# A kernel for an adaLN block with attention: the order of SyncE's transfers, and three places of the last batch

## The chip, the cores and the metric

The program runs on one core of a Trainium2 chip. The metric is the device time in microseconds of one execution. The engines are TensorE (PE, products; PEld its weight loads), VectorE (DVE), ScalarE (ACT), GpSimd (POOL) and SyncE (SP), which here issues nearly all transfers. Each engine works through its own instructions in the order they are written and waits only where a semaphore wait stands.

## The reference, cut to what matters

Eight batches (B = 8) of 512 tokens with 128 features. The attention has 16 heads of 8 features, and its weights are a rational function of the logits instead of an exponential.

```python
x = L0_attn_x
mod = (_silu(L0_c) @ L0_wmod).reshape(L0_c.shape[0], 6, 1, -1)
sa, ca, ga, sb, cb, gb = (mod[:, 0], mod[:, 1], mod[:, 2], mod[:, 3], mod[:, 4], mod[:, 5])
ga = (2 * (ga >= 0) - 1) * jnp.maximum(jnp.abs(ga), 0.25)
gb = (2 * (gb >= 0) - 1) * jnp.maximum(jnp.abs(gb), 0.25)
h = _layernorm(x, axis=-1) * (1 + ca) + sa
x = x + ga * _L0_attn_ref(h, L0_attn_w_qkv, L0_attn_w_out, L0_attn_b_out)   # 16 heads of 8
h = _layernorm(x, axis=-1) * (1 + cb) + sb
x = x + gb * _L0_ffn_ref(h, ...)               # 128 -> 512 -> 512 -> 128, weights +1 and -1, relu
...
def _stablemax3_s(x):
    pos = 1.0 + x * (1.0 + 0.5 * x * (1.0 + x / 3.0))
    neg = 1.0 / (1.0 - x * (1.0 - 0.5 * x * (1.0 - x / 3.0)))
    return jnp.where(x >= 0, pos, neg)
def stablemax3(logits, axis=-1):
    logits = logits - jnp.max(logits, axis=axis, keepdims=True)
    s = _stablemax3_s(logits)
    return s / jnp.sum(s, axis=axis, keepdims=True)
```

## The kernel before

**Steps.** All five engines walk the same count of steps s. Batch b has the steps s = 16 b + n with n from 0 to 15; the count begins one batch early (b = -1) and ends two batches late (b = 8 and 9), since the parts of a batch are spread over several. One step handles one group, a sixteenth of a batch's attention: two heads, all queries and half of the keys. Four groups in a row belong to the same four heads, a quad, and a batch has four quads.

**One step, by engine.** TensorE (`pe_step`): the score products Z (L466) of the group of the next step, the logits into SA (L481) of the group seven steps ahead (AHEAD), of which only the maxima are wanted, the product of the weights with V into OP (L498), which runs five steps behind (AV_BEHIND), and between them the pieces of a list of other products ("misc"), at the places "a", "c" and "d". ScalarE (`act_step`): the square of Z (L537) twice, the evictions of misc products at their places, den_sq (L609) and den_inv (L612) at the steps that AT gives, then prob (L548) of the group two steps behind. VectorE (`dve_step`): the cubic (L710) twice and the maxima (L719) twice, and at every fourth step the work that turns a quad's maxima into rows (L729, L733, L739, whose result is the tile mp). GpSimd (`pool_step`): the square of cub (L836), and the smaller work of the normalisations and gates.

**The list of misc products.** MISC[b] gives name, batch offset and places. x1 is the output projection and first residual, h2T the transposed second normalisation, l0_0 to l0_3 and l1_0 to l1_3 the four blocks of the two hidden layers, y the last layer and second residual. An entry ("l1_3", -2, [(5, "d", 4)]) in MISC[8] is the block l1_3 of batch 6, made in four chunks in step 5 at place "d"; ScalarE evicts a product at the same step and place as its last chunk. On ScalarE the place "c" stands ahead of take_numerators, den_sq, den_inv and prob, and "d" behind them.

**The way from the attention to x1.** When a quad has its four steps through OP, ScalarE copies OP to OT (L599, in the first step of a quad, n = 0, 4, 8 or 12). One step later SyncE issues four transfers that gather numerators and denominators from OT into nd (L969). When the fourth quad of a batch is gathered, which is issued in step 5 of the next batch, ScalarE inverts the denominators (den_sq then den_inv), GpSimd (VectorE in batch 8) multiplies num by den in step 7 (att), and x1 stands in step 8 on TensorE. For the first quad of a batch the gather also waits until x1 of the batch before is made, since it writes the tile that x1 reads.

**SyncE's order.** `sp_step` issues, in this order within a step: loads of gates and input (step 0), the writes of the split q and k to memory (step 3, `write_parts`), the gather of nd (steps 1, 5, 9, 13), eight transfers that put the maxima mp as rows into QH (the same steps, L981), the reads of q and k parts for the quad that begins its logits two steps on (steps 2, 6, 10, 14, `read_parts`), and the output. The rows from mp are needed by the first scores of their quad, two steps later.

Of the kernel before, what the change touches and what calls it, by code (L numbers as in the profile page):

```python
# [15 lines left out]
B = 8  # L16
# [3 lines left out]
HD = D // H  # L20
QUAD = 4
NQ = H // QUAD
TB = S // P
# [30 lines left out]
AV_BEHIND = 5  # L54
# [35 lines left out]
]  # L90

MISC[B] = [
# [12 lines left out]
MAIN_AT = {"xbg": 6, "wog": 5, "den_sq": 6, "den_inv": 6, "att": 7, "st2": 9, "mv2": 10, "rs2": 11, "x1n": 11,  # L105
           "w2g": 8, "st1": 6, "mv1": 7, "rs1": 9, "xn": 10}
AT = {b: MAIN_AT for b in range(FIRST, B)}
AT[B - 1] = MAIN_AT | {"w2g": 4, "st2": 8, "mv2": 8, "rs2": 9, "x1n": 9}
AT[B] = MAIN_AT | {"den_sq": 5, "den_inv": 5, "w2g": 2, "st2": 8, "mv2": 8, "rs2": 9, "x1n": 9}
AT[B + 1] = MAIN_AT | {"w2g": 0}  # L110
TAIL = ("att", "x1n")

# [1 line left out]
def live(beta):  # L114
    return 0 <= beta < B
# [14 lines left out]
def adaln_block(nc, x, w_qkv, w_out, b_out, k0, k1, k2, s0, s1, s2, c, wmod, out):  # L130
# [7 lines left out]
    with ExitStack() as ctx:  # L138
        def sb(name, shape, dt=F32):
            return ctx.enter_context(nc.sbuf_tensor(name, shape, dt))  # L140

        def sem(name):
            return ctx.enter_context(nc.semaphore(name))
# [19 lines left out]
        OT = sb("OT", [P, 2, S])  # L163
        nd = sb("nd", [P, 2, S])
# [9 lines left out]
        x1 = sb("x1", [P, TB, D])  # L174
        x1k = sb("x1k", [P, TB, D])
        x1n = sb("x1n", [P, TB, D])
# [16 lines left out]
        st2 = sb("st2", [P, TB, 6])  # L193
        mv2 = sb("mv2", [P, TB, 2])
        rs2 = sb("rs2", [P, TB])
# [71 lines left out]
        s_ot = sem("s_ot")  # L267
        s_gat = [sem(f"s_gat{g}") for g in range(2)]
# [3 lines left out]
        s_made = {m[0]: sem("made_" + m[0]) for m in MAIN}  # L272
# [21 lines left out]
        def need(eng, s, n):  # L294
            if n > 0:
                eng.wait_ge(s, n)
# [40 lines left out]
        def write_parts(eng, name, beta):  # L337
            src, dst, places = (SQ, parts_q, PLACES_Q) if name == "q" else (SK, parts_k, PLACES_K)
            for a in range(PARTS):
                if a == 0:  # L340
                    eng.wait_ge(s_hi, 2 * beta + "qk".index(name) + 1)
                elif beta == 0:
                    eng.wait_ge(s_taken[name], 1)
                else:
                    eng.wait_ge(s_lo, 2 * (beta - 1) + "qk".index(name) + 1)
                for place in places[a]:
                    to = dst[:, :, :, place].rearrange("g e d r s -> (g e d) r s")
                    eng.dma_start(to, src[:, a, :].bitcast(F32)).then_inc(s_parts[name], 16)

        def read_parts(eng, to, of, g, s_done):  # L350
            for e in range(2):
                eng.dma_start(to[ROWS * e:ROWS * e + R_PROD, 2 * g:2 * g + 2, :].bitcast(F32),
                              of[g, e].rearrange("d c r s -> (d c) (r s)")).then_inc(s_done[g], 16)
# [578 lines left out]
        def sp_step(sp, s):  # L932
            b, n = s // H, s % H

            if n == 0 and live(b - 1):
                if b == 1:
                    sp.wait_ge(s_gw, 16)
                need(sp, s_xbg, b - 1)
                sp.dma_start(gA[:, :], gate_rows[b - 1:b, 0:2 * D].partition_broadcast(P)).then_inc(s_gA, 16)
                sp.wait_ge(s_taken["x1"], b - 1) if b > 1 else None  # L940
                sp.dma_start(xb[:, :, :], x_t[:, (b - 1) * TB:b * TB, :]).then_inc(s_xb, 16)
            if n == 0 and live(b - 2):
                need(sp, s_w2g, b - 2)
                sp.dma_start(gB[:, :], gate_rows[b - 2:b - 1, 2 * D:3 * D].partition_broadcast(P)).then_inc(s_gB, 16)
            if n == 0 and live(b + 2):
                sp.wait_ge(s_xn, b + 2)
                sp.dma_start(xa[:, :, :], x_t[:, (b + 2) * TB:(b + 3) * TB, :]).then_inc(s_xa, 16)

            if n == 3 and live(b + 1):
                beta = b + 1  # L950
                need(sp, s_qk[NQ - 1], beta * LOADS * 16)
                need(sp, s_qh[NQ - 1], beta * 2 * 16)
                write_parts(sp, "q", beta)
                if beta > 0:
                    write_parts(sp, "k", beta)

            if b == FIRST and n == 9:
                sp.wait_ge(s_gate, 6)
                sp.dma_start(gate_rows, g_row).then_inc(s_gw, 16)

            quad, tb = (s - 1 - AV_BEHIND) // QUAD, (s - 1 - AV_BEHIND) % QUAD
            if 0 <= quad < B * NQ and tb == TB - 1:
                beta, g = quad // NQ, quad % NQ
                sp.wait_ge(s_ot, quad + 1)
                if g == 0:
                    need(sp, s_made["x1"], beta)
                for j in range(QUAD):
                    r = 32 * g + HD * j
                    sp.dma_start(nd[r:r + HD, :, :], OT[32 * j:32 * j + 2 * HD, quad % 2, :]).then_inc(s_gat[quad % 2], 16)  # L969

            if (s + AHEAD - 4) % QUAD == 0 and 0 <= s + AHEAD - 4 < GROUPS:
                quad = (s + AHEAD - 4) // QUAD
                g = quad % NQ
                sp.wait_ge(s_mp, quad + 1)
                need(sp, s_z, 8 * (quad - NQ + 1))
                rows_g = QH[:, 2 * g:2 * g + 2, :].rearrange("p r (t k i) -> p r t k i", t=TB, k=P // 32)
                for a in range(PARTS):
                    r = R_MAX + a
                    for k in range(P // 32):
                        of = 32 * k + QUAD * TB * a  # L980
                        sp.dma_start(rows_g[r:r + ROWS + 1:ROWS, :, :, k, :].bitcast(F32), mp[of:of + QUAD * TB, quad % 2, :])\  # L981
                            .then_inc(s_mrow[g], 16)

            if (s + AHEAD + LEAD) % QUAD == 0 and 0 <= s + AHEAD + LEAD < GROUPS:
                quad = (s + AHEAD + LEAD) // QUAD
                beta, g = quad // NQ, quad % NQ
                need(sp, s_z, 8 * (quad - NQ + 1))
                if g == 0:
                    sp.wait_ge(s_parts["q"], (beta + 1) * 4 * 16)
                if quad == 0:  # L990
                    sp.wait_ge(s_one, 3)
                read_parts(sp, QL, parts_q, g, s_qk)
                if quad > 0:
                    if quad == 1 or g == 0:
                        sp.wait_ge(s_parts["k"], (beta + 1) * 4 * 16)
                    read_parts(sp, KH, parts_k, g, s_qk)
                read_parts(sp, QH, parts_q, g, s_qh)
                if quad == 0:
                    sp.wait_ge(s_con, 2)
                    for e in range(2):  # L1000
                        r = ROWS * e + R_CON
                        sp.dma_start(QH[r:r + 2, :, :].bitcast(F32), const_q).then_inc(s_rows, 16)

            for name, off, pieces in MISC[b]:
                if name == "y" and live(b + off) and pieces[-1][0] + 1 == n:
                    sp.wait_ge(s_taken["y"], b + off + 1)
                    sp.dma_start(out_t[:, (b + off) * TB:(b + off + 1) * TB, :], y[:, :, :]).then_inc(s_out, 16)

        @block.sync
        def _(sp):  # L1010
            sp_setup(sp)
            steps(lambda s: sp_step(sp, s))
            sp.wait_ge(s_out, 16 * B)
# [24 lines left out]
```

## Time and profile before

| what | value |
|---|---|
| time, median of 3 runs | 745.12 us (742.36 to 745.38) |
| the profiled execution | 745.38 us, its span 743.5 us |
| TensorE busy | 643.4 us (87%) |
| VectorE busy | 632.2 us (85%) |
| ScalarE busy | 598.5 us (81%) |
| GpSimd busy | 596.2 us (80%) |
| mean granted clock of TensorE | 0.913 of full speed |
| chain of waits that ended last | PE 47%, DVE 23%, ACT 16%, issue 12%, DMA 2% |

The span runs from the first to the last instruction, and the execution's own time is 1.9 us longer. The page's shares are means over the start (to about 120 us, where TensorE's clock is at half), the steady batches, and an end of some 80 us in which the last attention drains and the last two feed-forward parts run with little beside them. The timelines give one engine's instructions in order of time, with the idle time ahead of one and what ended it in brackets.

### The profile page before, as it was taken

Reading aid. Unit: us, or ns where it says so; the run is one execution under the profiler, and the core shown is the slowest. Engines: PE = TensorE matmul, PEld = TensorE weight load, DVE = VectorE, ACT = ScalarE, POOL = GpSimd, SP = SyncE. Lnnn points to the kernel's source line nnn. Section 1 sums busy time; section 2 is a strip of 40 time slices with the busy share of each in tenths; the row PEclk is TensorE's granted clock in tenths of the full one; section 3 lists DMA queues with packets and bytes.
Section 4 is the critical chain, followed back from the end, with each engine's and each line's share of the span. In section 5 each row is a group of like instructions: output and inputs, shape, how many; then the busy total and the mean of one; then the engine's idle time right before and its main releaser. Section 6 shows DMA issues by size and latency. Waiting matters only on the chain.

```text
span 743.5 us, 9627 instructions
## 1 busy us (share of the span) xinstructions
PE 643.4 (87%) x2993; PEld 247.0 (33%) x2993; DVE 632.2 (85%) x778; ACT 598.5 (81%) x555; POOL 596.2 (80%) x404
## 2 busy tenths in 40 slices
PE   5466887776889999899989898999999999987987
PEld 3122222223222343233422352334323443342354
DVE  6889998997999999999999999999999999964110
ACT  2037687987899989998999899998999899979731
POOL 7229787897979998899889997999889887986610
PEclk9555557977799999999999999999999999999999
DMA  4424113140134113331224013411332131001000
GB/s 136 155 58 156 44 51 86 54 161 9 50 90 162 46 50 104 115 101 52 74 73 163 19 50 104 164 47 49 89 132 83 51 90 50 9 10 35 26 19 14
DMA packets 43670, 56.36 MB, mean 76 GB/s; under 512 B 11436, under 2 KB 27076, under 8 KB 43620
## 3 DMA queue, kind: packets, MB, share of 16 engines
q1 hardware_dynamic: 42948, 54.44, 24.4%
q10 hardware_dynamic: 672, 1.31, 0.5%
q8 instruction: 24, 0.39, 0.2%
q14 instruction: 26, 0.21, 0.1%
HBM read 32.06 MB, written 18.89 MB: 69 GB/s over the span
## 4 chain that ended last, share of the span: by engine, by line
PE 47%; DVE 23%; ACT 16%; issue 12%; DMA 2%; SPq 0%; ACTq 0%; POOL 0%; DVEq 0%; POOLq 0%
DVE mx L719 10%; PE OP L498 10%; PE MB L423 10%; DVE cub L710 9%; PE SA L481 7%; PE Z L466 7%; ACT sq L537 7%; ACT prob L548 5%; PE MB L433 4%; PE SA L423 2%; ACT hid L591 2%; PE MB L404 1%; PE MB L398 1%; PE MB L405 1%; DVE st L767 1%
## 5 line engine op out<-in xcount | busy, mean ns | idle before, releaser
L836 POOL TENSOR_TENSOR cub<-cub 128x2048 f32<-128x2048 f32 x128 | 460.5, 3602 | 72.9 <-DVE cub L710 72.0
L537 ACT ACTIVATE sq<-Z,shift 128x1024 f32<-128x1024 f32 x256 | 281.7, 1119 | 81.5 <-PE Z L466 80.3
L710 DVE SCALAR_TENSOR_TENSOR cub<-sq,Z 128x1024 f32<-128x1024 f32 x256 | 309.4, 1210 | 25.8 <-ACT sq L537 25.4
L719 DVE TENSOR_REDUCE mx<-SA 128x2 f32<-128x1024 f32 x248 | 301.6, 1216 | 29.9 <-PE SA L481 26.7
L548 ACT ACTIVATE prob<-cub 128x2048 f32<-128x2048 f32 x128 | 245.0, 1916 | 0.0
L481 PE MATMUL SA<-KH,QL 64*128 64x512 f32 x496 | 130.9, 524 | 46.4 <-DVE mx L719 38.1
L466 PE MATMUL Z<-QH,KH 64*128 64x512 f32 x512 | 138.2, 536 | 19.1 <-DVE cub L710 15.6
L498 PE MATMUL OP<-prob,Vq 128*16 128x512 f32 x1024 | 147.9, 654 | 0.4 <-ACT OT L599 0.4
L466 PEld LDWEIGHTS Z<-QH,KH 64*128 64x128 f32 x512 | 52.0, 199 | 209.0 <-DVE cub L710 124.0
L423 PE MATMUL MB<-hid,W 128*128 128x512 f32 x216 | 119.5, 641 | 0.3 <-ACT hid L591 0.3
L481 PEld LDWEIGHTS SA<-KH,QL 64*128 64x128 f32 x496 | 51.4, 204 | 135.8 <-DVE mx L719 104.2
L591 ACT ACTIVATE hid<-MB,sv 128x512 f32<-128x512 f32 x57 | 39.6, 694 | 4.2 <-PE MB L423 2.7
L423 PEld LDWEIGHTS MB<-hid,W 128*128 128x128 f32 x216 | 32.8, 188 | 29.7 <-issue 28.2
L416 PE MATMUL MB<-h2T,W 128*128 128x512 f32 x60 | 33.6, 642 | 9.7 <-ACT hid L591 7.9
L498 PEld LDWEIGHTS OP<-prob,Vq 128*16 128x16 f32 x1024 | 17.3, 95 | 40.4 <-issue 34.1
L433 PE MATMUL MB<-W2G,hid 128*128 128x128 f32 x192 | 28.0, 289 | 0.0
L433 PEld LDWEIGHTS MB<-W2G,hid 128*128 128x128 f32 x192 | 23.6, 193 | 5.8 <-issue 5.8
L806 POOL TENSOR_TENSOR rs<-mv,eps 128x4 f32<-128x4 f32 x16 | 3.3, 204 | 21.6 <-DVE mv L773 13.7
L599 ACT ACTIVATE OT<-OP 128x512 f32<-128x512 f32 x32 | 19.1, 598 | 1.7 <-PE OP L498 1.7
L423 PE MATMUL SA<-hid,W 128*128 128x512 f32 x40 | 17.8, 596 | 0.9 <-ACT hid L591 0.9
L808 POOL TENSOR_TENSOR rs<-rs,half 128x4 f32<-128x4 f32 x16 | 16.3, 1017 | 1.3
L395 PE MATMUL MB<-hT,wq 128*128 128x512 f32 x16 | 10.7, 754 | 7.2 <-ACT hT L559 7.2
(124 smaller groups left out, 417.0 us busy)
## 6 DMA issues: line engine op xcount, KB each, us to landing
parts_q<-SQ SPq DMA_DIRECT2D x32, 256.0 KB, 2.5
QL<-parts_q SPq DMA_DIRECT2D x64, 128.0 KB, 2.5
QH<-parts_q SPq DMA_DIRECT2D x64, 128.0 KB, 2.8
KH<-parts_k SPq DMA_DIRECT2D x62, 128.0 KB, 2.7
parts_k<-SK SPq DMA_DIRECT2D x28, 256.0 KB, 2.7
QH<-mp SPq DMA_DIRECT2D x256, 2.0 KB
nd<-OT SPq DMA_DIRECT2D x128, 32.0 KB
xa<-L_attn_x SPq DMA_DIRECT2D x8, 256.0 KB, 3.5
```

Of the source, the lines that this page charges most:

```text
L416: mm = nc.tensor.matmul(bank, W0[:, m * P:(m + 1) * P], h2T[:, :], start=True, stop=True)
L423: mm = nc.tensor.matmul(bank, W1[:, kc, m * P:(m + 1) * P], hid[0][:, kc, :], start=(kc == 0), stop=(kc == KC - 1))
L433: nc.tensor.matmul(bank4[:, t, :], hid[1][:, kc, t * P:(t + 1) * P], W2G[:, kc, :], start=(kc == 0), stop=False)
L466: mm = nc.tensor.matmul(Z[:, h, e * S:(e + 1) * S], KH[rows, 2 * g + r, keys], QH[rows, 2 * g + r, :], start=True, stop=True)
L481: mm = nc.tensor.matmul(unit_bank(m, u)[:, e, :], QL[rows, 2 * g + r, qt * P:(qt + 1) * P], KH[rows, 2 * g + r, :], start=True, stop=True)
L498: mm = nc.tensor.matmul(OP[32 * j:32 * j + 2 * HD, :], Vq[:, tb, hh, :, :].rearrange("p d a -> p (d a)"), slot[:, tb % 2, j % 2, :], start ...
L537: nc.scalar.activation(sq[:, h, :], Z[:, h, :], ACT.Square, bias=shift[:, 0:1]).then_inc(s_sq, 1)
L548: nc.scalar.activation(prob[:, m % RING, :], cub[:, m % RING].rearrange("p a n -> p (a n)"), RSQRT)\
L591: nc.scalar.activation(hid[layer][:, j, :], bank, ACT.Relu, scale=sv[:, layer:layer + 1])\
L710: nc.vector.scalar_tensor_tensor(cub[:, m % RING, h, :], sq[:, h, :], CUB_ADD, Z[:, h, :], ALU.add, ALU.mult).then_inc(s_cv, 1)
L719: nc.vector.tensor_reduce(to, unit_bank(m, u)[:, :, :], AX_X, ALU.max).then_inc(s_mx, 1)
L836: nc.gpsimd.tensor_tensor(ff, ff, ff, ALU.mult).then_inc(s_fp, 1)
```

## The change

Three edits. In `sp_step` the block that issues the mp rows moves ahead of the block that gathers nd; each keeps its waits. In AT[B] (batch 8) the entries den_sq and den_inv go, so that both come from MAIN_AT, which has them in step 6 instead of 5. In MISC[B] the block l1_3 stands at (5, "c") instead of (5, "d").

```diff
--- before.py
+++ after.py
@@ -90,7 +90,7 @@
 ]
 
 MISC[B] = [
-    ("l1_1", -2, [(0, "c", 2), (1, "d", 2)]), ("l1_2", -2, [(4, "d", 4)]), ("l1_3", -2, [(5, "d", 4)]),
+    ("l1_1", -2, [(0, "c", 2), (1, "d", 2)]), ("l1_2", -2, [(4, "d", 4)]), ("l1_3", -2, [(5, "c", 4)]),
     ("x1", -1, [(8, "a", 4)]), ("y", -2, [(8, "c", 4)]), ("h2T", -1, [(11, "c", 4)]),
     ("l0_0", -1, [(12, "a", 4)]), ("l0_1", -1, [(12, "c", 4)]),
     ("l0_2", -1, [(13, "a", 4)]), ("l0_3", -1, [(13, "c", 4)]),
@@ -106,7 +106,7 @@
            "w2g": 8, "st1": 6, "mv1": 7, "rs1": 9, "xn": 10}
 AT = {b: MAIN_AT for b in range(FIRST, B)}
 AT[B - 1] = MAIN_AT | {"w2g": 4, "st2": 8, "mv2": 8, "rs2": 9, "x1n": 9}
-AT[B] = MAIN_AT | {"den_sq": 5, "den_inv": 5, "w2g": 2, "st2": 8, "mv2": 8, "rs2": 9, "x1n": 9}
+AT[B] = MAIN_AT | {"w2g": 2, "st2": 8, "mv2": 8, "rs2": 9, "x1n": 9}
 AT[B + 1] = MAIN_AT | {"w2g": 0}
 TAIL = ("att", "x1n")
 
@@ -958,16 +958,6 @@
                 sp.wait_ge(s_gate, 6)
                 sp.dma_start(gate_rows, g_row).then_inc(s_gw, 16)
 
-            quad, tb = (s - 1 - AV_BEHIND) // QUAD, (s - 1 - AV_BEHIND) % QUAD
-            if 0 <= quad < B * NQ and tb == TB - 1:
-                beta, g = quad // NQ, quad % NQ
-                sp.wait_ge(s_ot, quad + 1)
-                if g == 0:
-                    need(sp, s_made["x1"], beta)
-                for j in range(QUAD):
-                    r = 32 * g + HD * j
-                    sp.dma_start(nd[r:r + HD, :, :], OT[32 * j:32 * j + 2 * HD, quad % 2, :]).then_inc(s_gat[quad % 2], 16)
-
             if (s + AHEAD - 4) % QUAD == 0 and 0 <= s + AHEAD - 4 < GROUPS:
                 quad = (s + AHEAD - 4) // QUAD
                 g = quad % NQ
@@ -980,6 +970,16 @@
                         of = 32 * k + QUAD * TB * a
                         sp.dma_start(rows_g[r:r + ROWS + 1:ROWS, :, :, k, :].bitcast(F32), mp[of:of + QUAD * TB, quad % 2, :])\
                             .then_inc(s_mrow[g], 16)
+
+            quad, tb = (s - 1 - AV_BEHIND) // QUAD, (s - 1 - AV_BEHIND) % QUAD
+            if 0 <= quad < B * NQ and tb == TB - 1:
+                beta, g = quad // NQ, quad % NQ
+                sp.wait_ge(s_ot, quad + 1)
+                if g == 0:
+                    need(sp, s_made["x1"], beta)
+                for j in range(QUAD):
+                    r = 32 * g + HD * j
+                    sp.dma_start(nd[r:r + HD, :, :], OT[32 * j:32 * j + 2 * HD, quad % 2, :]).then_inc(s_gat[quad % 2], 16)
 
             if (s + AHEAD + LEAD) % QUAD == 0 and 0 <= s + AHEAD + LEAD < GROUPS:
                 quad = (s + AHEAD + LEAD) // QUAD
```

SyncE in the steps 5 and 6 of a batch in the middle, the kernel before (nd and mp as above; QL, QH and KH are the tiles that take the parts of q and k):

```order
L969 DMA nd<-OT 8x2x512 x4
L981 DMA QH<-mp 2x8x32 x8
L352 DMA QL<-parts_q 32x1024 x2
L352 DMA KH<-parts_k 32x1024 x2
L352 DMA QH<-parts_q 32x1024 x2
```

The same place on SyncE with the change:

```order
L971 DMA QH<-mp 2x8x32 x8
L982 DMA nd<-OT 8x2x512 x4
L352 DMA QL<-parts_q 32x1024 x2
L352 DMA KH<-parts_k 32x1024 x2
L352 DMA QH<-parts_q 32x1024 x2
```

The gather moved behind the eight mp transfers, and behind their wait for the transpose on VectorE; the reads stay last.

ScalarE in the steps 4 to 8 of batch 8 (hid from MB or SA are evictions of l1 blocks, nd from nd den_sq and den_inv), the difference:

```order
 L599 ACTIVATE OT<-OP 128x512
-L591 ACTIVATE hid<-SA,sv 128x512
-L609 ACTIVATE nd<-nd 128x512
-L612 ACTIVATE nd<-nd 128x512
-L591 ACTIVATE hid<-SA,sv 128x512
+L591 ACTIVATE hid<-SA,sv 128x512 x2
+L609 ACTIVATE nd<-nd 128x512
+L612 ACTIVATE nd<-nd 128x512
 L573 ACTIVATE x<-MB 128x512
```

The eviction of l1_3 moved from behind the two operations on nd to ahead of them. On TensorE, VectorE and GpSimd the order is the same as before.

## Rows read from the trace of the kernel before

**Rows 1.** Windows, a steady stretch: busy us of each engine, clock, DMA.

```profile
core 0: us, PE busy (x) PEld busy (x) DVE busy (x) ACT busy (x) POOL busy (x), PEclk, DMA share, GB/s
315.00:395.00 80.00, 74.82 (x376) 28.43 (x372) 76.46 (x93) 74.03 (x70) 73.89 (x52) 1.00 0.28 84
```

**Rows 2.** Timeline of SyncE, batch 3, step 5: start, us, engine, line, tile, count.

```profile
317.92 2.97 SPq L969 DMA_DIRECT2D nd<-OT  x4
321.00 4.34 SPq L981 DMA_DIRECT2D QH<-mp  x8
```

**Rows 3.** Timeline of VectorE and ScalarE, batch 3, steps 5 to 7.

```profile
320.13 0.20 DVE L739 STREAM_TRANSPOSE mp<-mx 128x32 f32<-128x32 f32 x1
...
326.74 0.62 ACT L609 ACTIVATE nd<-nd 128x512 f32<-128x512 f32 x1
...
329.73 1.10 ACT L537 ACTIVATE sq<-Z,shift 128x1024 f32<-128x1024 f32 x1
```

**Rows 4.** Timeline of VectorE, batch 3, steps 8 and 9.

```profile
331.48 1.18 DVE L710 SCALAR_TENSOR_TENSOR cub<-sq,Z 128x1024 f32<-128x1024 f32 x1
332.58 1.21 DVE L719 TENSOR_REDUCE mx<-SA 128x2 f32<-128x1024 f32 x1
...
338.22 1.23 DVE L719 TENSOR_REDUCE mx<-SA 128x2 f32<-128x1024 f32 x1 [0.95 <-PE SA L481]
```

**Rows 5.** Timeline of TensorE, batch 3, steps 7 and 8.

```profile
328.15 0.49 PE L466 MATMUL Z<-QH,KH 64*128 64x512 f32 x2
...
333.85 0.50 PE L481 MATMUL SA<-KH,QL 64*128 64x512 f32 x2
...
335.69 0.49 PE L404 MATMUL MB<-woG,nd 128*128 128x128 f32 x2
...
337.67 0.50 PE L481 MATMUL SA<-KH,QL 64*128 64x512 f32 x2
```

**Rows 6.** Timeline of all engines, batch 1, steps 5 to 8.

```profile
155.72 0.20 DVE L739 STREAM_TRANSPOSE mp<-mx 128x32 f32<-128x32 f32 x1
...
164.31 0.62 ACT L609 ACTIVATE nd<-nd 128x512 f32<-128x512 f32 x1
...
168.44 1.22 DVE L710 SCALAR_TENSOR_TENSOR cub<-sq,Z 128x1024 f32<-128x1024 f32 x1 [0.75 <-ACT sq L537]
```

**Rows 7.** Timeline of ScalarE and VectorE, step 8 of batch 6, then of batch 7.

```profile
570.28 2.10 ACT L537 ACTIVATE sq<-Z,shift 128x1024 f32<-128x1024 f32 x2
...
571.41 1.22 DVE L710 SCALAR_TENSOR_TENSOR cub<-sq,Z 128x1024 f32<-128x1024 f32 x1
...
650.46 1.22 DVE L710 SCALAR_TENSOR_TENSOR cub<-sq,Z 128x1024 f32<-128x1024 f32 x1 [0.16 <-ACT sq L537]
```

**Rows 8.** Timeline of all engines, batch 8, steps 4 to 8 (the tail).

```profile
700.57 7.13 PE L423 MATMUL SA<-hid,W 128*128 128x512 f32 x16
700.70 0.60 ACT L599 ACTIVATE OT<-OP 128x512 f32<-128x512 f32 x1 [1.70 <-PE OP L498]
701.33 2.81 SPq L969 DMA_DIRECT2D nd<-OT  x4
...
705.85 0.63 ACT L609 ACTIVATE nd<-nd 128x512 f32<-128x512 f32 x1 [0.86 <-DMA nd<-OT]
...
707.17 0.69 DVE L777 TENSOR_TENSOR nd<-nd 128x512 f32<-128x512 f32 x1 [15.63 <-ACT nd L612]
707.74 0.69 ACT L591 ACTIVATE hid<-SA,sv 128x512 f32<-128x512 f32 x1 [0.60 <-PE SA L423]
707.96 0.46 PE L404 MATMUL MB<-woG,nd 128*128 128x128 f32 x2 [0.26 <-issue]
```

**Rows 9.** Windows in batch 7, steps 9 and 10.

```profile
657.00:660.00 3.00, 0.80 (x8) 0.22 (x4) 2.96 (x11) 2.19 (x3) 1.65 (x3) 1.00 0.00 0
660.00:663.00 3.00, 3.00 (x20) 1.49 (x20) 2.19 (x4) 2.21 (x2) 2.72 (x8) 0.77 0.16 36
```

**Rows 10.** Timeline of TensorE, batch 1, step 8, from x1 to the logits.

```profile
174.13 0.79 PE L404 MATMUL MB<-woG,nd 128*128 128x128 f32 x2
...
177.44 0.50 PE L481 MATMUL SA<-KH,QL 64*128 64x512 f32 x2
```

## The prediction

> **What bounds the kernel now.** I read the windows first. In a batch of the steady middle VectorE is busy 76.46 of 80 us, TensorE 74.82, ScalarE 74.03 and GpSimd 73.89, at the full clock [rows 1]. No engine has much to give, so what matters is who waits for whom at one place. The page's chain of waits alternates between VectorE's maxima and cubic (L719, L710), TensorE's products and ScalarE's square (L537). Then I read SyncE's timeline at step 5 of a batch, because two of the three edits sit in its order, and ScalarE's, VectorE's and TensorE's timelines for the three steps behind it. Last came the timeline of the end, where little overlaps: there the last gather, two operations on the denominators, a product on VectorE and the product x1 follow each other.
>
> In the rows the reader is to see this. In batch 3 SyncE starts the gather of nd at 317.92, before the maxima of that step are transposed, and only then the eight small transfers of mp [rows 2]. The transpose that fills mp starts at 320.13 and takes 0.20, and den_sq (L609) starts at 326.74, with no wait noted before it [rows 3]. So the gather, issued by 320.89, was long there.
>
> **Edit 1, the order on SyncE (mp rows ahead of the gather).** The order changes at 29 steps (steps 9, 13, ... 121 of the whole count), without one instruction more. At each, SyncE now stands at the wait for mp and behind that instruction are queued the four gathers, the six reads of the next quad, and at the steps 2, 3 and 0 that follow the output store, the writes of parts and the loads of gates and input.
>
> Who waits for a gather? Only the gather of a batch's last quad has a near reader: it is issued in step 5 and den_sq waits for it in step 6. That is 7 times (batches 1 to 7) with mp in front; the eighth, in the tail, has no mp beside it and is not moved past anything.
> The new landing time, counted from the end of the transpose of mp: semaphore to SyncE 0.03 (at the end, 701.33 against OT's 700.70 + 0.60 [rows 8]), eight mp transfers 4.34 [rows 2], a gap of 0.1 (3.08 from the gather's start to mp's start, of which it takes 2.97 [rows 2]), four gathers 2.90 (2.81 in rows 8, 2.97 in rows 2), and the landing. For the landing I have one row: the last gathers end at 701.33 + 2.81 = 704.14 and den_sq, which waited for them, starts at 705.85, so 1.71 [rows 8]. Sum 0.03 + 4.34 + 0.1 + 2.90 + 1.71 = 9.1.
> The bounds of the landing: that row was taken with an idle queue; zero from below is excluded, since the four transfers of 32 KB must be done; behind eight mp transfers it may be 0.5 us longer, and if the four overlap better, 0.5 shorter.
> Now the time that is there. In batch 3, from 320.33 to 326.74, 6.41 us; the same distance, to 0.01, stands in batches 2 to 7 (six of them). ScalarE so stands 9.1 - 6.4 = **2.7 us** before den_sq. In batch 1, where the clock is lower and the steps longer, it is 164.31 - 155.92 = 8.4 [rows 6], a stall of 0.7.
>
> The Trainium skill (DMA: Bandwidth & Descriptors, section "Anatomy of one DMA — SWDGE (gpsimd) path") gives a transfer issued another way a fixed cost of about 2.0 us whatever its size. From the start of the last gather's issue this trace shows some 2.4 (0.7 of issue and 1.71). By 2.0 each stall would be 0.4 shorter and the time 759.4 as an estimate; the row is of this queue, so it decides.
>
> What of a stall reaches the end? Behind den_sq ScalarE still has den_inv, a prob and then the square of step 8, at 329.73 [rows 3]. The cubic of that step starts at 331.48 [rows 4], while the square would have let it go 1.13 after its own start (570.28 to 571.41 [rows 7]), at 330.86. That is 0.6 of cover. So in batches 2 to 5 VectorE loses 2.66 - 0.62, about 2.0. Its next work is the maxima at 332.58, and TensorE's next logits start at 333.85, 1.27 behind them [rows 4, 5]: they need the buffer that these maxima free, so TensorE loses the same 2.0. From there it runs without a gap through x1 (335.69) to the logits at 337.67, for which VectorE then waits 0.95 [rows 4, 5]. That wait is TensorE's lateness and moves along, so it absorbs nothing. GpSimd's product att waits for den_inv too, but GpSimd had a square of cub before it, so its delay is smaller and x1, itself 2.0 later, does not see it. 4 x 2.0 = 8.0.
> In batch 6 the statistics of the next input are gone from VectorE, and the cubic starts exactly when the square lets it [rows 7]: no cover, 2.7. In batch 7 the cubic already waits 0.16 for the square [rows 7]: 2.7. In batch 1 it waits 0.75 for it [rows 6]: the whole 0.7. Sum of edit 1: 0.7 + 8.0 + 2.7 + 2.7 = **14.1**.
>
> What edit 1 might give back: mp rows start earlier, in batch 3 by 321.00 - 320.36 = 0.64, elsewhere by at most the gather's own 3.07, where both are ready together. Their reader is the first score product of a quad, two steps later. It starts at 328.15 with no wait noted [rows 5], and the mp transfers were issued by 325.34 [rows 2]; with the 1.71 from above they landed at 327.1. Taken as zero. The reads of the next quad end some 2 us later, with two steps (about 10 us) to their reader, and the writes of parts move by the same 2 us and are still done before step 5. Zero also, hidden under those steps.
>
> **Edit 2 and 3, the tail (den_sq and den_inv from step 5 to 6 of batch 8; l1_3 taken at "c").** TensorE's order does not change. On ScalarE the eviction of l1_3 now stands ahead of den_sq. Before, den_sq starts at 705.85 when the gather lands, while TensorE is in the sixteen products that end at 707.70, and l1_3's eviction follows at 707.74 [rows 8]. Now ScalarE waits for those products first: eviction 707.74 to 708.43, den_sq at 708.4, the product on VectorE 1.32 later (705.85 to 707.17), x1 on TensorE 0.79 behind that (707.96), at 710.5 [rows 8]. Before it was 707.96: **2.5 us** late. What hides it? Nothing: TensorE has the y product queued behind x1, and the normalisation behind x1 ends all but when y does. Bounds: 2.4 if the eviction's end overlaps den_sq as it can, and 2.6. What the earlier eviction buys is hid for y, which stands behind x1 anyway: zero.
>
> **Sum.** The profiled execution took 745.38 (span 743.5, 1.9 around it); the median shown is 745.12, so it stands for it. 745.4 + 14.1 + 2.5 = **762.0**.
>
> **Rivals.**
> A. The forecast, with the landing half a microsecond to either side: 7 x 0.5 = 3.5, so 758 to 766. Chance 0.58.
> B. The clock falls as well. After a stretch with 0.80 of 3 us busy on TensorE the granted clock was 0.77 in the next one [rows 9], that is, at its lower level of 1.2 GHz for part of it. The new pauses are about as long (2.0 to 2.7, with one small product inside) and come seven times, and in the tail once. At the lower level in batch 1 the x1 product took 177.44 - 174.13 = 3.31, against 337.67 - 335.69 = 1.98 at the upper one [rows 5, 10], 1.3 more. Seven times 1.3 (batches 2 to 7 and the tail) is 9.3: 771. Against it: the one such row has a whole pause of 2.2 without any product. Chance 0.17. The Trainium skill (TensorE: Matmul & The Clock Gate, "What's actually happening") has activity release the throttle and the throttled state as the default; the rows agree, and do not say from which pause on.
> C. Part of the stall is absorbed later in the batch, or ScalarE's order recovers because prob and square have more air than I see: half of edit 1, 745.4 + 7 + 2.5 = 755. ScalarE's 6 us of idle in a batch speak for it, VectorE's unbroken row of work against. Chance 0.13.
> D. The gather lands in time after all and only the tail is left: 745.4 + 2.5 = 748, no change that can be told. It would need SyncE to issue side by side what the rows show one after the other. Chance 0.08.
> E. The other side, faster: TensorE does wait today for mp rows at the heads of quads, hidden in waits noted as VectorE's. The 29 places then gain between 0.64 (the row shown) and 3.07 each; with 1.0, 29 us, and 745.4 + 16.6 - 29 = 733. It decides from 16.6 / 29 = 0.6 us a place on. Against it stands the head of a quad without any wait [rows 5]. Chance 0.04.
>
> **How the numbers follow.** Predicted is A, 762. B's and C's sizes are within reach of the bounds, so the range goes from 753 to 771. About 0.5% (3.7 us) is what a measurement of this kernel can tell from no change: faster 0.04 (E), same 0.08 (D), slower 0.88 (A, B, C).
>
> **What would show it.** In the new profile den_sq (L609) has a wait on the gather before it in batches 2 to 7, of 2.7 us, and in batch 1 of 0.7; SyncE's gather starts 4.4 behind the transpose of mp; the cubic of step 8 waits for the square; from one den_sq to the next it is 2 us longer in the steady batches. In the tail x1 starts 2.5 after the last l1_3 product has ended. Wrong would be: no wait before den_sq (D), batches as long as before with it (C), a granted clock under 1 in the windows of steps 7 to 9 (B).

## The result, and the profile after

| | before | with the change |
|---|---|---|
| time, median of 4 runs | 745.25 us (742.36 to 745.94) | 768.98 us (763.43 to 777.27) |
| ratio, 95% interval | | 1.030 (1.023 to 1.037) |
| span of the profiled execution | 743.5 us | 766.8 us |
| busy: TensorE, VectorE, ScalarE, GpSimd | 643, 632, 599, 596 us | 644, 632, 598, 596 us |

The ratio leaves out the run of 777.27 us, which is on record as a slow one. No engine does more than before; 23.3 us of span were added as waits. The first wait is the one that was forecast. SyncE's timeline in step 5 of batch 3, which answers to [rows 2]:

```profile
324.29 4.44 SPq L971 DMA_DIRECT2D QH<-mp  x8
328.77 2.88 SPq L982 DMA_DIRECT2D nd<-OT  x4
331.75 0.84 SPq L352 DMA_DIRECT2D QL<-parts_q  x2
```

VectorE's transpose of mp in the same step:

```profile
324.05 0.21 DVE L739 STREAM_TRANSPOSE mp<-mx 128x32 f32<-128x32 f32 x1
```

ScalarE in steps 6 to 8 of batch 3, for [rows 3]:

```profile
329.65 1.11 ACT L537 ACTIVATE sq<-Z,shift 128x1024 f32<-128x1024 f32 x1 [0.22 <-PE Z L466]
333.47 0.63 ACT L609 ACTIVATE nd<-nd 128x512 f32<-128x512 f32 x1 [2.70 <-DMA nd<-OT]
...
336.47 2.10 ACT L537 ACTIVATE sq<-Z,shift 128x1024 f32<-128x1024 f32 x2
```

The gather starts 4.51 us after the end of the transpose (324.26 to 328.77), and den_sq 9.21 after it (forecast 9.1), where before it came 6.41 after it. The bracket says what was not there before: 2.70 us idle, ended by the gather. What it does to VectorE and TensorE in steps 8 and 9, for [rows 4, 5]; first VectorE:

```profile
337.59 1.22 DVE L710 SCALAR_TENSOR_TENSOR cub<-sq,Z 128x1024 f32<-128x1024 f32 x1 [2.11 <-ACT sq L537]
...
344.37 1.23 DVE L719 TENSOR_REDUCE mx<-SA 128x2 f32<-128x1024 f32 x1 [0.95 <-PE SA L481]
```

then TensorE:

```profile
338.87 0.50 PE L466 MATMUL Z<-QH,KH 64*128 64x512 f32 x2 [1.42 <-DVE cub L710]
340.00 0.50 PE L481 MATMUL SA<-KH,QL 64*128 64x512 f32 x2 [0.63 <-DVE mx L719]
```

VectorE's cubic waits 2.11 for the square where it had 0.6 of cover and no wait, and its later wait of 0.95 for TensorE is the same as before, so nothing of the loss came back: 2.70 of stall less 0.6 of cover is 2.1. The waits of the whole span (from whom to whom: us in total, times, longest):

```profile
DVE cub L710 <- ACT sq L537: 39.0, 40, 3.1
ACT nd L609 <- DMA nd<-OT: 17.9, 7, 2.7
```

Before, the first of these was 25.4 and the second 0.9, once, in the tail. Now the tail, for [rows 8]:

```profile
720.04 7.13 PE L423 MATMUL SA<-hid,W 128*128 128x512 f32 x16
720.18 0.60 ACT L599 ACTIVATE OT<-OP 128x512 f32<-128x512 f32 x1 [1.70 <-PE OP L498]
720.80 2.81 SPq L982 DMA_DIRECT2D nd<-OT  x4
...
727.22 0.69 ACT L591 ACTIVATE hid<-SA,sv 128x512 f32<-128x512 f32 x1 [2.75 <-PE SA L423]
727.80 0.62 ACT L609 ACTIVATE nd<-nd 128x512 f32<-128x512 f32 x1
...
729.11 0.69 DVE L777 TENSOR_TENSOR nd<-nd 128x512 f32<-128x512 f32 x1 [18.09 <-ACT nd L612]
729.91 0.46 PE L404 MATMUL MB<-woG,nd 128*128 128x128 f32 x2 [2.73 <-issue]
```

From the start of TensorE's sixteen products x1 starts 9.87 later, before 7.39: 2.48 us, forecast 2.5. den_sq no longer waits for the gather (which had landed); it stands behind the eviction of l1_3, and that behind the products. The clock fell here too, later than the rows above: x1's first piece still took 0.46, its last two took this:

```profile
731.37 0.64 PE L404 MATMUL MB<-woG,nd 128*128 128x128 f32 x2
731.80 0.64 PE L405 MATMUL MB<-xb,ident 128*128 128x128 f32 x2
```

At the full clock such a piece takes 0.39. From the start of x1 to the start of the last piece of y took 7.73 us (729.91 to 737.64), before 6.11 (707.96 to 714.07), so 1.6 came on top of the 2.5; the end of the kernel in the table below shows 1.4 of it.

A ruler that all the traces share is VectorE's transpose of mp, once a quad. The time from the one in step 5 to the one in step 9 holds the pause; from step 9 to the next step 5, in the steady batches, nothing changed (59.7 us in either kernel).

| us from step 5 to step 9 | batch 1 | 2 | 3 | 4 | 5 | 6 | 7 | last transpose to the end |
|---|---|---|---|---|---|---|---|---|
| before | 24.62 | 20.45 | 20.45 | 20.44 | 20.43 | 19.87 | 21.53 | 82.2 |
| with the change | 24.09 | 24.12 | 22.68 | 22.59 | 22.57 | 24.25 | 26.17 | 86.1 |
| difference | -0.5 | +3.7 | +2.2 | +2.2 | +2.1 | +4.4 | +4.6 | +3.9 |

Batches 3 to 5 show the forecast 2.0. Batches 2, 6, 7 and the tail show some 1.5 to 2 more than the forecast for each. Windows of the changed kernel in batch 2, steps 7 to 9, have the reason (PEclk is the third number from the end):

```profile
254.00:257.00 3.00, 1.46 (x8) 0.50 (x12) 3.00 (x3) 3.00 (x4) 3.00 (x5) 0.97 0.00 0
257.00:260.00 3.00, 3.00 (x16) 1.52 (x9) 2.46 (x4) 2.10 (x2) 3.00 (x2) 0.50 0.00 0
```

In batch 3, at the same place, the clock stayed up:

```profile
336.00:339.00 3.00, 1.58 (x6) 0.51 (x6) 1.41 (x2) 3.00 (x4) 3.00 (x2) 1.00 0.00 0
339.00:342.00 3.00, 2.37 (x15) 0.71 (x16) 3.00 (x3) 2.99 (x4) 3.00 (x6) 1.00 0.00 0
```

The pauses before are alike (1.31 and 0.63 us in batch 2, 1.42 and 0.63 in batch 3, as the timelines give them), and the outcome is not: the granted clock is at 1.2 GHz behind one and at 2.4 GHz behind the other. The four times of the changed kernel lie 14 us apart, those of before 4. Falls at more or fewer places in each execution would do that, but this is not shown: the trace covers one execution.

### The profile page after: what moved, and what is told of

Its sections match the earlier page's. It is cut to its first block, busy times and chain, and to the rows that moved or that the text cites. A ratio compares the mean times of both kernels' runs of the same rounds, so it can differ in the third digit from the quotient of the medians.

```text
span 766.8 us, 9627 instructions
## 1 busy us (share of the span) xinstructions
PE 644.4 (84%) x2993; PEld 250.1 (33%) x2993; DVE 631.9 (82%) x778; ACT 598.2 (78%) x555; POOL 596.3 (78%) x404
## 3 DMA queue, kind: packets, MB, share of 16 engines
q10 hardware_dynamic: 672, 1.31, 0.5%
## 4 chain that ended last, share of the span: by engine, by line
PE 40%; DVE 24%; ACT 15%; issue 14%; SPq 3%; DMA 2%; ACTq 0%; POOL 0%; DVEq 0%; POOLq 0%
DVE mx L719 12%; DVE cub L710 10%; PE OP L498 9%; ACT sq L537 7%; PE MB L423 6%; PE SA L481 6%; PE Z L466 5%; ACT prob L548 5%; PE MB L433 3%; PE SA L423 2%; SPq L971 2%; ACT hid L591 2%; PE MB L404 1%; PE MB L405 1%; PE MB L398 1%
## 5 line engine op out<-in xcount | busy, mean ns | idle before, releaser
L481 PE MATMUL SA<-KH,QL 64*128 64x512 f32 x496 | 128.5, 514 | 52.7 <-DVE mx L719 44.2
L466 PE MATMUL Z<-QH,KH 64*128 64x512 f32 x512 | 134.9, 523 | 32.8 <-DVE cub L710 29.2
L404 PE MATMUL MB<-woG,nd 128*128 128x128 f32 x64 | 15.8, 336 | 4.4 <-issue 2.7
L609 ACT ACTIVATE nd<-nd 128x512 f32<-128x512 f32 x8 | 5.0, 629 | 17.9 <-DMA nd<-OT 17.9
```

Of the source, the lines that this page charges most:

```text
L466: mm = nc.tensor.matmul(Z[:, h, e * S:(e + 1) * S], KH[rows, 2 * g + r, keys], QH[rows, 2 * g + r, :], start=True, stop=True)
L481: mm = nc.tensor.matmul(unit_bank(m, u)[:, e, :], QL[rows, 2 * g + r, qt * P:(qt + 1) * P], KH[rows, 2 * g + r, :], start=True, stop=True)
```

## The experiments

Ratios are to runs of the kernel before taken on the same chip beside them. Line numbers shift where an edit adds lines.

**1 and 2. The two parts apart.** The order on SyncE alone:

```diff
-            quad, tb = (s - 1 - AV_BEHIND) // QUAD, (s - 1 - AV_BEHIND) % QUAD
...
             if (s + AHEAD - 4) % QUAD == 0 and 0 <= s + AHEAD - 4 < GROUPS:
...
+            quad, tb = (s - 1 - AV_BEHIND) // QUAD, (s - 1 - AV_BEHIND) % QUAD
...
```

> Only the order on SyncE changes: mp rows ahead of the gather at all 29 steps; batch 8 as before. Theory (den_sq waits for the late gather in step 6): 14 us plus 1.7 for each batch in which TensorE's clock falls after the pause, so 760 to 766 us; den_sq waits 2.2 to 2.7 us for the gather seven times, and the tail behind the last mp transpose lasts 82 us as before. Rival (the tail edits carry a good part): under 755.

Measured: 764.08 us, ratio 1.026 (1.023 to 1.030). The ruler reads 24.9, 24.1, 22.7, 22.6, 22.6, 24.1, 26.2, then 82.4 for the end. This is the change's table with the tail of before. The rival, that the tail carries a good part, is out. The two places in batch 8 alone:

```diff
-    ... ("l1_3", -2, [(5, "d", 4)]),
+    ... ("l1_3", -2, [(5, "c", 4)]),
-AT[B] = MAIN_AT | {"den_sq": 5, "den_inv": 5, "w2g": 2, "st2": 8, "mv2": 8, "rs2": 9, "x1n": 9}
+AT[B] = MAIN_AT | {"w2g": 2, "st2": 8, "mv2": 8, "rs2": 9, "x1n": 9}
```

> Only the tail: den_sq and den_inv in step 6 of batch 8 and l1_3 taken at c; SyncE as before. Theory: x1 starts 2.5 us later, and 1.2 more where the clock falls behind TensorE's pause of 2.7 us: 748 to 749. Rival (hidden behind the y product): 745.

Measured: 747.61 us, ratio 1.0045 (1.0012 to 1.0077), in the median 3.4 us over its neighbours and just under the 748 that was expected. With the 19.9 us of experiment 1 that makes 23.3; the change cost 23.7 between its medians. In the profiled execution the end behind the last transpose took 87.3, 5 more than before, and TensorE's timeline shows what of it is the clock:

```profile
708.78 0.77 PE L404 MATMUL MB<-woG,nd 128*128 128x128 f32 x2 [2.73 <-issue]
709.34 0.63 PE L405 MATMUL MB<-xb,ident 128*128 128x128 f32 x2
```

The first two pieces of x1 took 0.77 and 0.63, where they take 0.46 [rows 8] and 0.39 (experiment 7, below) at the full clock: behind the 2.73 us pause TensorE ran all of x1 and the first half of y at the lower level. From the start of x1 to the last piece of y took 9.02 us (708.78 to 717.80), so here the clock cost 2.9, in the changed kernel 1.6.

**3 and 4. Which of the 29 places costs.** The exchanged order in step 5 alone, and everywhere but in step 5:

```diff
+            def gather():
...
+            def maxima_rows():
...
+            for part in (maxima_rows, gather) if n == 5 else (gather, maxima_rows):
+                part()
```

The second has n != 5 in the condition.

> The order on SyncE is exchanged in step 5 of each batch alone (8 of the 29 places, 7 of them ahead of a den_sq), batch 8 as before. Theory (only the gather of the fourth quad has a near reader): the whole of the SyncE edit, within 1 us of the run with all 29 places exchanged, 760 to 766. Rival (later reads and part writes at the other steps carry part of it): clearly less.

> The order on SyncE is exchanged everywhere but in step 5, batch 8 as before. Theory: no change, 744 to 746, and no wait of den_sq. Rival (later reads cost, or earlier mp rows pay): over 748, or under 743.

Measured: 761.56 us, ratio 1.024 (1.019 to 1.029), for step 5 alone; 743.24 us, ratio 0.998 (0.995 to 1.0005), for all the others. The first is 2.5 us under experiment 1, where within 1 us was expected; three of its four runs (760.6 to 762.0) lie under all four of experiment 1 (763.5 to 764.8), and the cause of that difference is not shown. The second lies 0.8 under the 744 to 746 expected, inside the noise. So the seven gathers with a den_sq one step behind are the whole of the loss that can be told; the other places and the later reads are hidden, as forecast, and earlier mp rows pay nothing (rival E falls). The ruler of the first has two new readings: batch 6 took 22.59, that is 2.7 over before, in a run where the clock stayed up there (1.00 in all windows from 583 to 595), and batches 2 to 4 took 25.5, 5.1 over before. Batch 5 took 23.95 and batch 7 took 25.42, 3.5 and 3.9 over. In batch 2 of that run the clock had fallen earlier, before the logits, and was low until the last piece of x1, as TensorE's timeline has it:

```profile
251.83 0.80 PE L481 MATMUL SA<-KH,QL 64*128 64x512 f32 x2 [0.63 <-DVE mx L719]
...
258.26 0.44 PE L405 MATMUL MB<-xb,ident 128*128 128x128 f32 x2
```

So all of x1 was slow. VectorE, TensorE and GpSimd do the same work in both cases: the same stall costs 2.1, 3.7 or 5.1 us, by what the clock does behind it.

**5 and 6. Wait or issue time.** In the first SyncE waits for mp ahead of the gather but issues the gather first; in the second four of the eight mp transfers stand ahead of it.

```diff
+            if (s + AHEAD - 4) % QUAD == 0 and 0 <= s + AHEAD - 4 < GROUPS:
+                sp.wait_ge(s_mp, (s + AHEAD - 4) // QUAD + 1)
+
             quad, tb = (s - 1 - AV_BEHIND) // QUAD, (s - 1 - AV_BEHIND) % QUAD
...
```

> SyncE waits for the transpose of mp ahead of the gather, but the eight mp transfers stay behind the gather; batch 8 as before. Theory (issue time of the eight transfers, 4.4 us, makes the gather late, the wait alone does not): the gather lands 4.7 us after the transpose, den_sq comes at 6.4 us, no stall, 744 to 746. Rival (the wait itself is what costs): 755 or more.

```diff
+            if (s + AHEAD - 4) % QUAD == 0 and 0 <= s + AHEAD - 4 < GROUPS:
...
+                for a in (0,):
...
             quad, tb = (s - 1 - AV_BEHIND) // QUAD, (s - 1 - AV_BEHIND) % QUAD
...
-                for a in range(PARTS):
+                for a in (1,):
...
```

> Four of the eight mp transfers ahead of the gather, four behind it; batch 8 as before. Theory: the gather lands 6.9 us after the transpose, den_sq stalls 0.5 us; in batches 2 to 5 the 0.6 us of cover swallow it, in 6 and 7 it counts: 745 to 747. Rival (every us of stall counts, no cover; or the clock falls all the same): 749 or more.

Measured: 744.81 us, ratio 1.002 (0.999 to 1.005), and 747.15 us, ratio 1.0045 (1.0014 to 1.0077), a little over its expected 747. With the wait alone den_sq never waits in a steady batch; with four transfers it waits 3.1 us in seven places: 0.9 of it is the tail's wait, which the kernel before has too, and batches 2 to 7 have some 0.4 each, here batch 3:

```profile
325.83 0.63 ACT L609 ACTIVATE nd<-nd 128x512 f32<-128x512 f32 x1 [0.38 <-DMA nd<-OT]
```

and batches 2 to 5 keep their 20.5 us: the cover of 0.6 swallows it, as worked out. Now the sizes can be set side by side. The gather has a slack of about 4.1 us in batch 3: with the landing of 1.71 from the prediction it was there by 322.6, and den_sq came at 326.74. Measured from the transpose, its start is 2.4 us later with the wait alone, 4.7 with the wait and four transfers, and 6.9 with the wait and eight. den_sq waits 0, 0.38 and 2.70: each time about what goes beyond 4.1. So the wait alone is free, since it stays inside the slack, but it is not nothing: it uses up 2.4 of the 4.1 us, and the issue time of what is put ahead then exceeds the rest.

One thing neither theory had: in both, TensorE now waits for mp rows (the waits of the first, then the one in batch 3):

```profile
PE Z L466 <- DMA QH<-mp: 14.0, 10, 3.6
```

```profile
326.43 0.50 PE L466 MATMUL Z<-QH,KH 64*128 64x512 f32 x2 [0.70 <-DMA QH<-mp]
```

Before that group was 3.5, once, at the start. The mp rows come up to 3.1 us later there, since gather and rows both start behind the wait. The stretches of batches 2 to 5 did not grow by it. Batch 6 took 20.44 instead of 19.87, where the same product waits 0.67, which the profile notes as "issue"; that the rows are its reason is likely and not shown. In batch 3 the rows' first transfer starts 3.32 us behind the start of the transpose (320.96, and 317.64) instead of 0.87, so 2.45 later, and TensorE comes 0.77 later for it (8.79 us behind the transpose instead of 8.02). The rows' slack so is about 1.7 us: earlier gains nothing, and more than 1.7 later makes TensorE wait. The prediction had about one, since it gave the rows the gather's landing time of 1.71; here the product started 1.13 behind the last issue (325.30).

**7. The clock by itself.** The changed kernel, with products of zeros put into TensorE's pauses. They add nothing to an open sum in OP, and in the tail they write to OP after it was last read.

```diff
+            def fill(count, start):
+                for k in range(count):
+                    j = k % QUAD
+                    nc.tensor.matmul(OP[32 * j:32 * j + 2 * HD, :], Vq[:, 0, j, :, :].rearrange("p d a -> p (d a)"),
+                                     zero[:, :], start=start, stop=start, skip_group_check=True)
             m = s + AHEAD
+            if n == 8 and 1 <= b < B:
+                fill(4 if b < 6 else 7, False)
+            if n == 8 and b == B:
+                pe.wait_ge(s_ot, B * NQ)
+                fill(9, True)
             scores(s + 1, 0)
```

> The changed kernel with products of zeros put into TensorE's new pauses: four ahead of the score product of step 8 (seven in batches 6 and 7), added to the open sum in OP, so that they change no result, and nine ahead of x1 in the tail, after OP was last read. Theory (what exceeds the forecast of 762 is the granted clock that falls to 1.2 GHz behind a pause): the clock stays at its upper level behind the pauses, batches 6 and 7 lose 2.7 each instead of 4.4, the tail 2.5 instead of 3.9; 761 to 764 against 766 to 769 for the changed kernel. Rival (something else makes these batches longer): as the changed kernel, or slower by the added products.

Measured: 757.72 us, ratio 1.020 (1.016 to 1.024), 6 runs from 756.0 to 762.4. den_sq still waits 16.6 us in seven places, and the ruler reads 22.56, 22.56, 22.56, 22.58, 22.57, 22.60, 24.12, then 83.2. Batches 2 to 5 are now all at plus 2.1, batch 6 at 2.7, batch 7 at 2.6, and from 198 us to the end of the last product the granted clock is at its upper level. The tail with the fill (L507) in TensorE's timeline, line numbers shifted by the edit:

```profile
715.50 2.75 PE L507 MATMUL OP<-zero,Vq 128*16 128x512 f32 x18
...
718.31 0.46 PE L405 MATMUL MB<-woG,nd 128*128 128x128 f32 x2
718.60 0.39 PE L406 MATMUL MB<-xb,ident 128*128 128x128 f32 x2
```

x1 starts no earlier (2.7 behind the last product) but runs at full speed to its end and through y: the last piece of y starts 6.10 us behind it, as before. So the rest beyond the forecast was the clock. The time is below the 761 to 764 that was expected. Three things of this trace, whose span is 753.9, are outside the sum of the forecast: batch 1 took 22.56 instead of 24.62; the end, at 83.2, also lost a drop of the clock that the kernel before has in batch 7 [rows 9]; and the largest, 3.2 us, lies ahead of the first fill (the transpose of step 5 of batch 1 stands at 152.5 instead of 155.7), so it is not the fill's.

**8. The reader one step later.** The exchanged order at all places, with den_sq and den_inv in step 7 and att in step 8; batch 8 is as in the kernel before.

```diff
-MAIN_AT = {"xbg": 6, "wog": 5, "den_sq": 6, "den_inv": 6, "att": 7, ...
+MAIN_AT = {"xbg": 6, "wog": 5, "den_sq": 7, "den_inv": 7, "att": 8, ...
```

> SyncE's order as changed at all 29 places, but den_sq and den_inv stand in step 7 of the steady batches instead of 6 and att on GpSimd in step 8 instead of 7; batch 8 as before. Theory: the gather has landed when ScalarE comes to it, no stall, and att ends just ahead of x1 in step 8: 744 to 748. Rival (the late gather costs in another way too, or att now holds x1 and GpSimd): 752 or more.

Measured: 745.18 us, ratio 1.001 (0.9985 to 1.004). The late gather costs nothing once its reader is late as well; att ends 0.66 ahead of x1 in batch 3 (330.42 + 1.29 on GpSimd, x1 at 332.37). In batch 7, where x1 stands at "a" and so earlier, the ruler reads 23.85 instead of 21.53. TensorE's timeline there has a longer pause ahead of x1 than the 0.88 of before:

```profile
651.66 0.49 PE L404 MATMUL MB<-woG,nd 128*128 128x128 f32 x2 [1.79 <-ACT hid L591]
```

ScalarE now has den_sq and den_inv ahead of that eviction, and behind the pause the granted clock was at 1.2 GHz from 652.3, so that the later pieces of x1 took 0.63. In this place the later reader has a price, and the ratio of 1.001 says that it is small.

**9 and 10. A version that beats both.** If pauses cost the clock, the kernel before should gain where its clock is low already, in batches 0 and 1.

```diff
+            open_sum = (s - AV_BEHIND) % QUAD > 0
+            if open_sum and AV_BEHIND < s < 2 * H - 2:
+                fill(2)
+            if s == 7 * H + 10:
+                fill(7)
```

Here fill adds only to a sum that is open. The second has H <= s < 2 * H - 2 in the condition, and fill(3).

> The kernel before, with products of zeros (which change no result) ahead of the score product: two in each step of batches 0 and 1 in which a sum in OP is open, seven in batch 7, step 10. Theory (TensorE's clock is at 1.2 GHz there because it pauses, and the steps are longer for it): the clock rises earlier and stays, a quad of batch 0 takes 19.1 instead of 20.5 us, batch 1 five us less, batch 7 1.5 less: 733 to 740. Rival (the added products stand in the way while the clock is low, or these stretches are bound by VectorE): 745 or more.

> The kernel before, with three products of zeros ahead of the score product in the steps of batch 1 in which a sum in OP is open, and seven in batch 7, step 10; nothing in batch 0. Theory: batch 1 up to five us shorter, batch 7 1.5: 738 to 742. Rival: no change or slower, 744 or more.

Measured: 741.48 us, ratio 0.9947 (0.992 to 0.997), and 741.67 us, ratio 0.9964 (0.9935 to 0.9992). Both beat the kernel before by some 3 us, and both intervals leave out no change. Batch 1's stretch is 20.4 us in both, as in the steady batches, against 24.6; the granted clock from 120 to 155 us is 1.00, before 0.85 (kernel of experiment 9):

```profile
120.00:155.00 35.00, 29.02 (x148) 8.17 (x148) 34.44 (x37) 32.27 (x28) 31.37 (x16) 1.00 0.41 124
```

This is not one execution alone: the mean granted clock of the twelve runs of experiment 9 is 0.949 to 0.960, that of the 23 runs of the kernel before beside them 0.909 to 0.942. The gain of experiment 9 is less than the 733 to 740 expected. The end took 85.3 and 84.1 instead of 82.2. The seven products in batch 7 took 1.90 us of TensorE without a pause there to fill, and start more than 5 us behind the end of the pause of 2.20 us that the kernel before has in this batch, so they cannot hold the clock through it. And batch 0 at the start varies by as much between executions without any fill (the seventh transpose of mp from the start, that of step 5 of batch 1, stands at 155.7 before and at 152.8 in experiment 1, which is the same up to there but for the order on SyncE).

## Why the prediction was right and where it was off

The measured 769 lies within 753 to 771 and slower was forecast at 0.88. The point of 762 missed by 7 us, and A's own 758 to 766 does not hold the measured time. One sum in it is off by 0.2: with the stalls 0.4 shorter seven times, 762 becomes 759.2, not 759.4. By its steps:

- **Landing of the gather, 9.1 us behind the transpose, stall 2.7**: right. 9.21 in batch 3, stalls 2.51 to 2.71 in batches 2 to 7.
- **Batch 1, stall 0.7**: off. It was 2.22, because ScalarE came to den_sq earlier in this execution; experiments 3 and 7 had 1.2. The stretch took 24.1 against 24.6 before, but the granted clock differs between the two executions there, so what this stall costs stays open.
- **Cover of 0.6, loss of 2.0 in batches 2 to 5, 2.7 in 6 and 7**: right where the clock stays up. 2.1 four times, 2.7 and 2.6 (experiment 7). The run with half the transfers shows the cover.
- **The other places, reads and writes of parts at zero, earlier mp rows at zero**: right (experiment 4). The landing of the rows was put too late, at 327.1; experiment 5 has them some 0.6 earlier.
- **Tail, 2.5**: right, 2.48. The sign given for it, x1 starting 2.5 behind the last l1_3 product, should have been 2.8 by the prediction's own 710.5 and 707.70; it is 2.7. The 2.5 is the delay against before.
- **The choice between A and B**: this is the step that failed. The forecast took A as the likeliest, with the clock up everywhere; the clock fell behind four of the seven pauses that B counts (batches 2 to 7 and the tail). Taking the sizes without a fall from experiments 3 and 7, the rest is 1.5 in batch 2, 1.7 in batch 6, 2.0 in batch 7 and 1.4 in the tail, 6.6 together. B had priced a fall at 1.3 and let it come seven times. The stall part measured is 4 x 2.1 + 2.7 + 2.6 + 2.5 = 16.2, and 16.2 + 6.6 = 22.8 of the 23.3 us; of the other 0.5 half lies in batches 0 and 1 and half is rounding. So a fall cost 1.6 on average (6.6 in four), more than 1.3. Had the clock fallen behind all seven, 762 and seven times 1.6 would be some 773, outside the range: that the measured time lies inside it owes something to luck. The argument set against B, that the one pause in the trace that was followed by a lower clock had no product inside, did not hold: in batch 2 the clock fell behind two pauses of 1.31 and 0.63 with products between. The prediction did name a clock under 1 in the windows of steps 7 to 9 as what would show B.
- **D and E**: experiment 4 (no gain, no loss without step 5) and the waits speak against both. **C** too: VectorE's 0.95 stayed.

The Trainium skill (TensorE: Matmul & The Clock Gate, "What's actually happening") has throttling as the default and activity as what releases it. Experiments 9 and 10 agree: 0.85 became 1.00 between 120 and 155 us when products of zeros were put in; so does experiment 7, where the clock stays up from 198 us to the last product.

## What to carry to other kernels

A block that moves behind another on an issuing engine takes on two delays: the other's wait and the issue time of all its transfers, here 2.4 and 4.5 us. Before moving it, look up the slack, the time from its landing to its first reader, and compare it with that sum: 6.9 against 4.1 left a stall of 2.7. The least slack does not decide which goes first. The mp rows have less (1.7), and still the gather belongs ahead of them in step 5, because it is ready before the transpose and delays them by only 0.6 in batch 3. The Trainium skill (DMA: Bandwidth & Descriptors, "Issuing engines are not separate DMA queues") says that transfers started by different engines run on the same 16 DMA engines, and that starting them on several engines saves only the time that it takes to start them. In this kernel that time is just what was short, 4.44 us for eight small transfers; no run here issues them from a second engine. And when a change adds pauses on TensorE, price the clock as its own term and once per pause, with a chance, since it made of one stall 2.1, 3.7 or 5.1 us.

## What I had not expected of the hardware

Products of zeros held the granted clock here: with 18 instructions on a tile of zeros in the tail's pause of 2.7 us, x1 and y behind it took 6.10 us to the last piece, as without a pause; the same pause left empty gave 7.73 (the changed kernel) and 9.02 (experiment 2). And equal pauses at the same place of successive batches (1.31 and 0.63 us in batch 2, 1.42 and 0.63 in batch 3) were followed once by a lower clock and once not. The pause of 2.20 us in batch 7 that the prediction set against B [rows 9] stands, as long to 0.01, in the traces of experiments 9 and 10, and there it was followed by either level:

```profile
651.99 0.50 PE L467 MATMUL Z<-QH,KH 64*128 64x512 f32 x2 [2.20 <-DVE cub L724]
...
651.01 0.79 PE L467 MATMUL Z<-QH,KH 64*128 64x512 f32 x2 [2.20 <-DVE cub L724]
```

The first row is of experiment 9, the second of experiment 10. So the length of the pause alone does not decide it. What tells the cases apart stays open; no run was made for it.
